# Score tiles of the layer 2 cross attention as two products on the row halves of TensorE, in a kernel of four Perceiver layers

## What was changed

Each score product of this stage becomes two. The first takes contraction rows 0 to 63, which hold the first four heads of the group, and writes columns 0 to 255 of the bank; the second takes rows 64 to 127 and the other four heads, and writes columns 256 to 511. At step i TensorE makes the first half of tile i and the second half of tile i - 1, which lies in another bank; the tile counts as scored with its second half. The terms left out are the products with the zeros of `QT`. The other stages keep their order.

```diff
@@ Columns.tensor
-                score(i).then_inc(S["scored"], 1)
+                if self.kind != "dca":
+                    score(i).then_inc(S["scored"], 1)
+                else:
+                    score(i, 0).then_inc(S["half_scored"], 1)
+            if self.kind == "dca" and 1 <= i <= self.NI:
+                pe.wait_ge(S["half_scored"], i)
+                score(i - 1, 1).then_inc(S["scored"], 1)
@@ cross_attention_L2
-                   "out_ready", "sums_cleared") as (block, S):
+                   "out_ready", "sums_cleared", "half_scored") as (block, S):
@@ cross_attention_L2, TensorE
-                def score(i):
+                def score(i, half):
+
                     g, t, lo, hi, m = C.at(i)
-                    if t == 0:
+                    if t == 0 and half == 0:
                         pe.wait_ge(S["QT_by_pool"] if g else S["QT_by_dve"], 1)
-                    if i == 0:
+                    if i == 0 and half == 0:
                         pe.wait_ge(S["keys_kept"], len(TURNS))
-                    return nc.tensor.matmul(C.score_bank(i, m), keysT[:, g, lo:hi], QT[:, g * HG:(g + 1) * HG, :], start=True, stop=True)
+                    rows, n = slice(half * SEQ, (half + 1) * SEQ), HG // 2
+                    heads, cols = g * HG + half * n, n * SEQ
+                    return nc.tensor.matmul(C.score_bank(i, m)[:, half * cols:(half + 1) * cols], keysT[rows, g, lo:hi],
+                                            QT[rows, heads:heads + n, :], start=True, stop=True)
```

## The program it belongs to

```python
y_dca = y[:, -DCA:, :]          # the last 16 rows of the context
y_main = y[:, :-DCA, :]         # 1585 rows
...
q = _ln((x @ Wq + bq).reshape(b, s1, H, HD), qn_w, qn_b)
kv = jnp.concatenate([y_main @ Wk + bk, y_main @ Wv + bv], axis=-1)
kv = kv.reshape(b, s2, H, 2 * HD)
k = _ln(kv[..., :HD], kn_w, kn_b)
v = kv[..., HD:]
ctx = _attn(qT, k.transpose(0, 2, 1, 3), v.transpose(0, 2, 1, 3))   # softmax(q k * SCALE) v
ctx_dca = _attn(qT, k_dca.transpose(0, 2, 1, 3), v_dca.transpose(0, 2, 1, 3))
ctx = ctx + DCA_WEIGHT * ctx_dca
return ctx @ Wo + bo
```

## Where the time went without the edit

| | |
|---|---|
| measured time, median of 2 runs | 559.95 us (559.68 to 560.23) |
| the profiled execution's own time | 561.61 us |
| its span on the slowest core | 560.2 us (cores 550.3 to 560.2) |
| PE busy | 456.2 us (81%), 2052 instructions |
| DVE busy | 351.4 us (63%) |
| ACT busy | 215.6 us (38%) |
| POOL busy | 114.3 us (20%) |
| L844, the score products | first at 343.3, last at 372.9 us, 52 passes, 27.1 us busy, mean 648 ns |
| L371, subtraction, all stages | 66.9 us busy, mean 676 ns |
| L400, running maximum, all stages | 27.6 us busy, mean 691 ns |

### Its profile

The page is one execution under the profiler, slowest core; times in us unless marked ns, Lnnn a source line. Parts: engine busy times, 40 slices in busy tenths (PEclk is TensorE's granted clock), DMA queues, the critical chain, the costliest instruction groups (busy, mean ns, idle before and its releaser), DMA issues. The chain is left out here.

```text
span 560.2 us, 6211 instructions; the slowest of 8 cores (550.3 to 560.2 us)
## 1 busy us (share of the span) xinstructions
PE 456.2 (81%) x2052; PEld 232.9 (42%) x2052; DVE 351.4 (63%) x680; ACT 215.6 (38%) x373; POOL 114.3 (20%) x99
## 2 busy tenths in 40 slices
PE   3999978879677776999989358987746699996975
PEld 1475423335444342544644034435522244453452
DVE  1635688986654522698877774898723249872442
ACT  0534524354121111677335334685211057751101
POOL 0001000685020000049400001082220002870000
PEclk9999988989896888999999556999556799998987
DMA  8990060000197699200043000000401740002930
GB/s 229 315 321 28 1 228 0 0 0 1 44 318 267 207 298 303 85 1 1 0 172 139 1 0 1 0 2 2 187 0 25 269 201 0 1 1 78 348 150 5
DMA packets 6223, 59.26 MB, mean 106 GB/s; under 512 B 1904, under 2 KB 2096, under 8 KB 2992
## 3 DMA queue, kind: packets, MB, share of 16 engines
q1 hardware_dynamic: 5056, 58.74, 31.0%
q10 hardware_dynamic: 1136, 0.13, 0.1%
HBM read 58.74 MB, written 0.13 MB: 105 GB/s over the span
## 5 line engine op out<-in xcount | busy, mean ns | idle before, releaser
L353 POOL TENSOR_TENSOR sums<-sums,weights 128x512 f32<-128x512 f32 (+2 forms) x62 | 85.4, 1377 | 10.9 <-ACT weights L334 4.2
L371 DVE TENSOR_TENSOR weights<-weights,psum 128x512 f32<-128x512 f32 (+2 forms) x104 | 66.9, 676 | 2.4 <-PE psum L270 2.4
L602 PE MATMUL psum<-weights 128*128 128x512 f32 (+1 forms) x104 | 49.1, 618 | 9.6 <-DMA weights<-w_keys 8.9
L340 ACT COPY weights<-psum 128x512 f32<-128x512 f32 (+2 forms) x78 | 45.2, 580 | 22.6 <-PE psum L526 11.8
L530 PE MATMUL psum<-weights 128*128 128x512 f32 (+1 forms) x104 | 48.4, 594 | 0.0
L708 DVE TENSOR_REDUCE key_var<-weights 128x8 f32<-128x1024 f32 (+1 forms) x26 | 31.6, 1218 | 25.4 <-ACT weights L674 25.4
L526 PE MATMUL psum<-QT,weights 128*128 128x512 f32 (+1 forms) x104 | 47.3, 592 | 0.0
L162 POOL TENSOR_TENSOR ln_rstd<-ln_var,power 64x1 f32<-64x1 f32 x11 | 5.9, 540 | 197.7 <-DVE ln_var L184 197.7
L334 ACT ACTIVATE weights<-weights 128x512 f32<-128x512 f32 (+2 forms) x52 | 31.7, 630 | 27.4 <-DVE weights L371 26.9
L334 ACT ACTIVATE weights<-weights,hidden 128x512 f32<-128x512 f32 (+1 forms) x52 | 35.6, 718 | 10.4 <-DVE weights L371 9.3
L674 ACT ACTIVATE weights<-psum 128x1024 f32<-128x1024 f32 (+1 forms) x26 | 26.5, 1024 | 28.9 <-PE psum L602 28.9
(11 more groups left out here) (433 smaller groups left out, 722.9 us busy)
## 6 DMA issues: line engine op xcount, KB each, us to landing
weights<-w_L_q SPq DMA_DIRECT2D x2, 2560.0 KB, 16.2
weights<-w_L_o SPq DMA_DIRECT2D x2, 2560.0 KB, 20.4
weights<-w_L0f_down SPq DMA_DIRECT2D x1, 3328.0 KB, 14.7
weights<-w_L0f_gate SPq DMA_DIRECT2D x1, 3264.0 KB, 20.8
weights<-w_L0f_up SPq DMA_DIRECT2D x1, 3264.0 KB, 29.1
weights<-w_L0x_q SPq DMA_DIRECT2D x1, 3072.0 KB, 18.7
weights<-w_L0x_o SPq DMA_DIRECT2D x1, 3072.0 KB, 29.8
weights<-w_L1f_w SPq DMA_DIRECT2D x1, 3072.0 KB, 13.4
```

What stands on the lines that cost most here:

```text
L340: nc.scalar.copy(self.probs[0:m, i, :], self.score_bank(i, m)).then_inc(S["kept"], 1)
L353: tensor_tensor(total[0:m, :], before, self.probs[0:m, j, :], ALU.add).then_inc(done, 1)
L371: nc.vector.tensor_tensor(x, x, M.bank[self.SPREAD[g]][0:m, :], ALU.subtract).then_inc(S["shifted"], 1)
L602: last = nc.tensor.matmul(M.bank[KEY_BANKS[n % 2] + j][0:hi - lo, :], M.ctxT[:, lo:hi], wk[:, at:at + BANK], start=True, stop=True)
```

## Timing with the edit

Slower: a run takes 0.55% more time than it did.

The changed kernel took 563.99 us (median), the kernel before 561.31 us in the same comparison; the ratio is 1.0055 with a 95% interval from 1.0039 to 1.0072, so it is slower by about 3.1 us (2.2 to 4.0). The ratio compares the means without the executions in which the cores of one die showed a lower clock, two of the changed kernel's eleven; the two medians lie 2.7 us apart.

What follows compares the result with a forecast made beforehand. The prediction took TensorE to set the pace only in the first 13 steps, and VectorE to be full from step 16. A gain of 1.3 us and a cost of 1.0 gave -0.3 us, so 559.7 us, range 557.9 to 561.9.

Steps and rivals of the forecast that it cites:

- That the row halves run together: Score products on TensorE: the two row halves overlap, inferred from column strips, at about 0.7; a tile then costs about 0.43 us.
- The first part, forecast to gain 1.3 us: Ahead of the first reduce, first 13 steps: about 0.7 us from shorter tiles plus some 0.6 us from faster low-clock passes.
- One, 0.6 us: First tiles, at granted clock 0.50: faster passes there give some 0.6 us more.
- The other term, 0.7 us: First 13 steps: VectorE's 0.69 us becomes the limit, 0.17 us less a tile; of 2.2 us about 0.7 stays.
- The joint, forecast to lose 1.0 us: Between first reduce and first subtraction: tile 15's late second half makes the first subtraction come 1.0 us later.
- a half tile behind the spread of the maxima: At the joint: tile 15's second half stands behind the spread (0.65 us); its scores end near 362.6, its maximum begins near 363.3.
- The second part, forecast to cost nothing more: From first subtraction to second reduce: full VectorE passes the joint's 1.0 us delay on, without a further cost.
- one bank less of slack: Score banks: the shortened slack should hold, as VectorE does about 2 us between a bank's release and next need.
- The strongest way to slower: Row halves run one after the other: gain gone, 1.0 us stays, about 0.1 us added in ten steps; 562 us.

## Afterwards

### Why the prediction was wrong

**The outcome and its main cause.** Forecast were 559.7 us, no change within 557.9 to 561.9; measured was 563.99 us against 561.31, slower by 0.55% (0.39 to 0.72%). The forecast had set out from 559.95 us, the median of two runs, so 1.4 us of the distance of 4.3 is the starting value. The rest is the change, which cost 2.7 us between the two medians and 3.1 by the ratio, where a gain of 0.3 was forecast. All but 0.5 us of the 3.1 lies in the changed stage, from VectorE's product that makes `QT` to its last addition of the cross attention: 50.9 us instead of 48.3, as medians over the eight cores. All places below are counted from the start of that product.

The main cause is a slower TensorE clock. The granted clock is 0.50 until 7.0 to 8.2 us after `QT`, where it was full from 3.7 to 4.8 us on seven of the eight cores before. It also falls to 0.50 again, on seven of eight cores, behind the joint, at which the first group's maxima are reduced and spread ahead of the first subtraction. Where the clock is alike, low until 6.9 to 7.2 us and then full to the end, the stage takes 49.7 us before (one core) and 50.1 us with row halves one step late (four cores of the kernel in which one unused product fills TensorE's idle time at the joint). So 0.4 of the 2.6 us are the change at an equal clock, and 2.2 go with the clock: about 1.4 with the late rise and 0.8 with the falls.

The second cause is that each score tile is complete one step later while every engine works through its steps in order; this eats what the overlap brings. With this lateness alone, halves of full rows that do not overlap, the stage took 52.6 us; with the same halves made in the tile's own step it took 48.35, and the kernel's time was 0.9999 of before. So the lateness costs 4.2 us (3.7 with the clock alike). The overlap of the row halves gives back 3.4 of them with the clock alike, but only 1.7 in the changed kernel as measured (50.9 us).

**That the row halves run together: right.** The prediction inferred it from the column strips. Four passes of 256 columns take 0.70 us on two row halves and 1.03 us with full rows. The Trainium skill, in "TensorEngine Tiling (Array Packing)", section "Theoretical Speedup", states up to 2x for a contraction of 64 or less; here, tails included, the trace shows 1.5x.

**The first part, forecast to gain 1.3 us: wrong, it lost 0.9.** This is the step that failed: up to the first reduction of the turned maxima (the first reduce) it took 18.75 us instead of 17.9. The gain was made of two terms. One, 0.6 us, was shorter passes while the clock is still low. It took for granted that the clock rises when it rose before. On the one core of the kernel before on which it rose as late as in the changed kernel, at 6.9 us, the first reduce came at 19.3 us; against this core the changed kernel gains the 0.6 us (18.7), but against the other seven (17.8 to 18.3) it loses. The kernel before prices the clock itself: risen at 3.7 us, the first reduce came at 17.8; at 4.8 us, at 18.3; at 6.9 us, at 19.3.

The other term, 0.7 us, was that a tile would fall from 0.86 to VectorE's 0.69 us at full clock. (The 0.86 is the pace of the tiles; 5.42 us for six of them, with the tail, are 0.90 each.) Nothing of it came. From the turn of the last keys' probabilities, where TensorE waits for VectorE between two score tiles, to the first reduce it took 7.8 us before and 7.9 us after. The overlap is used up there by the lateness: the tiles are not in a steady state, TensorE waits for other engines at the start of this stretch and again in it, and half a tile now stands behind each wait. In the run with the lateness alone the stretch took 8.95 us, and the copy behind the first wait waited 1.75 us for its tile instead of 0.57.

**The joint, forecast to lose 1.0 us: near in size, 1.2.** From the first reduce to the first subtraction it took 3.3 us instead of 2.1. The mechanism named was a half tile behind the spread of the maxima; a second, behind their turn, was not counted. Making these two halves in their own steps brought the first subtraction 0.7 us forward, so they account for that much; the remaining 0.5 us stayed. And nothing was won by it: the next late tile kept VectorE waiting 0.67 us, on the cores with full clock the second reduce came at 35.5 us with and without, and the stage took 50.8 us. This speaks for the lateness of all tiles, and not of these two halves, as what holds up VectorE from there on; no run took it away from the later tiles too.

**The second part, forecast to cost nothing more: right only at full clock.** From the first subtraction to the second reduce it took 13.4 us on the one core whose clock stayed at 1.00, nearly as before (13.3); on the other seven the clock fell to 0.50 on the way, and the median was 14.2. With an unused product in TensorE's idle time at the joint, six cores kept their clock there and took 13.4 us. So one bank less of slack holds with overlapped halves, and the 0.8 us are the clock's. With full rows, equally late, it took 14.3 us at full clock.

**The strongest way to slower** was sized at 562 us and tied to row halves that do not overlap. They did overlap, and it became slower all the same; the run in which they could not cost 1.0079 of before, about 4.4 us, twice what that sentence had for it. That the clock could answer to the change stood in no term.

**What stays open.** Why the clock rises later and falls again with row halves. The comparison at equal clock rests on one core of the kernel before, though the full rows in their own step give the same on theirs (49.8 us); no run held the row halves and took the lateness away without adding a wait. The Trainium skill says in "TensorEngine Tiling (Array Packing)", section "Restrictions and Gotchas", that different row tiles cannot access the same PSUM bank simultaneously. By that rule both halves of a tile cannot overlap within its own bank; this was not tried here.

### What to carry to other kernels

Halving a product's time is worth little where another engine follows within a fifth of its pace (0.86 against 0.69 us here), and a tile that is complete a step later must be priced at every point at which an engine in fixed order waits for something else: here 4.2 us over 26 tiles when nothing overlaps. Read such a change from its dependency steps (first tile, waits between tiles, joints), not from the steady pace. And look at the granted clock after making TensorE's work shorter: here the halves on half the rows cost back at half speed more than they had saved. Compare cores with a like clock before a loss is put down to the order of the work.

### What was not expected of the hardware

- With row halves the granted clock stayed at 0.50 while TensorE was busy without a gap in the records. Full rows, with or without the lateness, had full clock 3.7 to 4.8 us after `QT` on 21 of 24 cores and at 6.9 to 7.0 us on the other three; row halves had it at 6.9 to 8.2 us on all 24 cores of three kernels, and with five halves made in their own step, behind a wait, only at 10.3 to 11.6 us.
- With full rows the clock never fell between the first score tile and the second reduce, on any of 24 cores in three kernels, although in the late one TensorE had some idle time as well (14.90 us busy of the 17.00 us from the joint on, clock 1.00). In the changed kernel, where TensorE was busy for 9.51 of the 13.40 us of the second part, it fell there on seven of eight cores; with two halves caught up at the joint on four, and with five caught up on none.
- One product of 128x512, put into idle time, moved these falls: at the joint it kept the clock up on six of eight cores and was worth 0.45 us of the stage; at the start it kept it up for 10 us on five cores, and was followed by nearly 14 us at 0.50 on them, 2.1 us of the stage lost.
